# Adding the experts' outputs to X by one-hot matmuls in PSUM instead of scatter-adds to DRAM

**Trace summary.** How to read it: one execution, slowest core, us unless ns; L and a number is a source line. 1 busy time by engine, 2 the same in 40 slices (tenths; PEclk the granted TensorE clock), 3 DMA queues, 4 the chain that set the end, 5 groups by cost and what they waited for, 6 DMA issues and landing times. The chain is left out here.

```text
span 1621.2 us, 28725 instructions
## 1 busy us (share of the span) xinstructions
PE 1258.2 (78%) x8808; PEld 811.7 (50%) x8808; DVE 1004.7 (62%) x3462; ACT 691.5 (43%) x1587; POOL 504.7 (31%) x730
## 2 busy tenths in 40 slices
PE   7899884362799999734429987899984788779998
PEld 5677663251355555433416653566652343356665
DVE  5877766633588887666217651676664776167676
ACT  6787870021677777301103554322221475522221
POOL 4544331272356655504624543000003330010000
PEclk9999995585699999856755997899995699889999
DMA  3000004022899999330254310000005431000001
GB/s 124 1 1 0 1 1 123 11 33 36 249 281 275 274 263 270 87 94 17 33 112 121 102 43 7 11 20 19 19 15 106 102 91 43 2 16 20 19 19 36
DMA packets 143339, 125.56 MB, mean 77 GB/s; under 512 B 12355, under 2 KB 137622, under 8 KB 143222
## 3 DMA queue, kind: packets, MB, share of 16 engines
q1 hardware_dynamic: 137590, 119.91, 27.6%
q0 software_dynamic: 5632, 4.20, 1.9%
HBM read 68.17 MB, written 54.00 MB: 75 GB/s over the span
## 5 line engine op out<-in xcount | busy, mean ns | idle before, releaser
L1590 DVE TENSOR_REDUCE a_nmax<-a_ps_n 128x2 f32<-128x512 f32 (+1 forms) x256 | 150.3, 619 | 75.1 <-PE a_ps_n L1396 42.3
L1904 ACT ACTIVATE f_act_h<-f_ps_a 128x512 f32<-128x512 f32 x136 | 81.2, 597 | 270.0 <-PE f_ps_a L1876 270.0
L1926 DVE SCALAR_TENSOR_TENSOR X<-f_ps_y,f_gate,X 128x128 f32<-128x128 f32 x544 | 153.1, 344 | 43.9 <-PE f_ps_y L1888 42.2
L1888 PEld LDWEIGHTS f_ps_y<-f_w,f_hT 128*128 128x128 f32 x1088 | 143.1, 193 | 74.3 <-issue 60.8
L1524 ACT ACTIVATE a_pT<-a_ps_w 128x512 f32<-128x512 f32 (+1 forms) x256 | 134.2, 545 | 99.0 <-PE a_ps_w L1381 97.6
L1170 POOL TENSOR_SCALAR a_sneg<-a_sneg,a_nmax 128x256 f32<-128x256 f32 x128 | 125.7, 984 | 99.1 <-DVE a_nmax L1080 99.0
L1888 PE MATMUL f_ps_y<-f_w,f_hT 128*128 128x128 f32 x1088 | 145.2, 277 | 9.9 <-DVE f_hT L1918 9.9
L1876 PE MATMUL f_ps_a<-f_zT,f_w 128*128 128x512 f32 x272 | 143.1, 609 | 0.0
L1877 PE MATMUL f_ps_b<-f_zT,f_w 128*128 128x512 f32 x272 | 141.4, 602 | 0.0
L1918 DVE TENSOR_TENSOR f_hT<-f_ps_b,f_act_h 128x512 f32<-128x512 f32 x136 | 94.1, 692 | 75.2 <-PE f_ps_b L1877 64.2
L1080 DVE CUSTOM_DVE_ANT_0 a_sneg<-a_ps_n,a_shifted 128x256 f32<-128x256 f32 x256 | 97.9, 420 | 44.9 <-PE a_ps_n L757 44.2
(11 more groups left out here) (326 smaller groups left out, 2780.2 us busy)
## 6 DMA issues: line engine op xcount, KB each, us to landing
a_scr<-a_psb SPq DMA_DIRECT2D x64, 514.0 KB, 6.1
a_shifted<-a_scr SPq DMA_DIRECT2D x64, 512.0 KB, 7.1
f_w<-in_experts SPq DMA_DIRECT2D x34, 192.0 KB, 2.4
a_stacks<-a_hi SPq DMA_DIRECT2D x32, 192.0 KB, 2.3
a_qT<-a_stacks SPq DMA_DIRECT2D x32, 192.0 KB, 3.3
a_kT<-a_stacks SPq DMA_DIRECT2D x32, 192.0 KB, 4.1
a_stacks<-a_mid SPq DMA_DIRECT2D x32, 128.0 KB, 1.9
f_wd<-in_W_down SPq DMA_DIRECT2D x4, 512.0 KB
```

The source lines that it names most:

```text
L1590: nc.vector.tensor_reduce(pair_columns(nmax[:, b % 2, it, :], quad, s), scores_bank(b, n)[:, :, 0:keys_of(it)], AX.X, ALU.max, negate=True ...
L1888: mm = nc.tensor.matmul(ps_y[c % 2][:, t, :], hT[:, c % 2, t * P:(t + 1) * P], w[:, k, 2, :], start=True, stop=True)
L1926: added = nc.vector.scalar_tensor_tensor(x, ps_y[c % 2][:, t, :], gate[:, c * CT + t, bass.ds(e + k, 1)], x, ALU.mult, ALU.add)
```

**Timings so far.**

| | before |
|---|---|
| median of 3 runs | 1624.54 us (1621.97 to 1626.0) |
| profiled execution, own time | 1623.01 us |
| its span in the trace | 1621.2 us |
| TensorE busy | 1258.2 us (78%) |
| VectorE busy | 1004.7 us (62%) |
| ScalarE busy | 691.5 us (43%) |
| GpSimd busy | 504.7 us (31%) |

**Reference program.**

```python
def _L0_ffn_ref(x, Wr, br, W_up, b_up, W_down, b_down):
    E = 8; GS = 2; F = int(128 * 4 * (2.0 / 3.0))       # F = 341
    xf = x.reshape(n_tok, h)                              # 2048 x 128
    k = n_tok // E                                        # 256
    Sm = jax.nn.softmax(xf @ Wr + br, axis=-1)
    G_t, idx_t = jax.lax.top_k(Sm.T, k)
    G = G_t.T; idx = idx_t.T
    tokens = xf[idx]
    group = jnp.arange(E) // GS
    mid = jax.nn.silu(jnp.einsum('keh,ehf->kef', tokens, W_up[group]) + b_up[group])
    out = jnp.einsum('kef,efh->keh', mid, W_down) + b_down
    return jnp.zeros_like(xf).at[idx].add(G[..., None] * out).reshape(b, s, h)

x = x + _L0_attn_a_ref(_layernorm(x), ...)
x = x + _L0_ffn_ref(_layernorm(x), ...)        # stage f0
x = x + _L0_attn_b_ref(_layernorm(x), ...)
x = x + _L0_ffn_ref(_layernorm(x), ...)        # stage f1
x = x + _L1_attn_a_ref(_layernorm(x), ...)
x = x + _L1_ffn_ref(_layernorm(x), ...)
x = x + _L1_attn_b_ref(_layernorm(x), ...)
x = x + _L1_ffn_ref(_layernorm(x), ...)
```

**Patch.** Each expert's rows get their bias and are multiplied on TensorE, as the weights of the matmul, with a float32 matrix of 128 slots by 2048 tokens that holds the slot's routing weight where the slot's token number equals the column's, and 0 elsewhere. VectorE makes one such matrix for each half of an expert (`dve_sent`). The products of all 8 experts are summed in four PSUM banks of 512 tokens (`pe_combine`), so the result is transposed; at the end ScalarE copies each bank to SBUF, TensorE turns it back, and VectorE adds it to X in SBUF. The copy of X in DRAM, the scatter-adds, the reload and the block that waits for it go. As the sums hold four banks, the experts' other products share single banks: the turned rows and the up products have one buffer in place of two. The one-hot of `dve_hot` has its token tiles innermost, and GpSimd makes the tables `slots_bf` and `tokens_f`.

```diff
...
             dve_positions(dve)
             dve_offsets(dve)
-            dve.wait_ge(reloaded, 16)
             for g in STEPS:
...
+SENT = 4
...
-        iota_bf = sb("iota_bf", [P, P], BF16)
+        slots_bf = sb("slots_bf", [P, P, TILES], BF16)
+        tokens_f = sb("tokens_f", [P, TILES, P])
...
-        weighed_bd = sb("weighed_bd", [P, 2, HALVES, DM])
-        place = sb("place", [P, TILES, E], BF16)
+        place = sb("place", [P, E, TILES], BF16)
-        hot = sb("hot", [P, 2, TILES, P], BF16)
+        hot = sb("hot", [P, 2, P, TILES], BF16)
+        sent = sb("sent", [P, SENT, TILES * P])
...
-        x_d = nc.dram_tensor(f"{stage}_x", [BATCH * SEQ, DM], F32)
         ps_x = [ps(f"ps_x{i}", [P, CT, P]) for i in range(2)]
         ps_l = ps("ps_l", [P, 512])
-        ps_h = ps("ps_h", [P, HALVES, 5])
-
-        ps_m = [[ps(f"ps_m{i}{j}", [P, 2, CAP]) for j in range(2)] if i else [ps_l[:].rearrange("p (t c) -> p t c", c=CAP),
-                ps("ps_m01", [P, 2, CAP])] for i in range(2)]
-        ps_d = ps("ps_d", [P, HALVES, DM])
+        ps_u = ps("ps_u", [P, 512])
+        ps_d = ps("ps_d", [P, 512])
+        ps_up = [ps_l[:, 0:CAP], ps_l[:, CAP:2 * CAP], ps_u[:, 0:CAP]]
+        ps_y = ps_d[:, 0:HALVES * DM].rearrange("p (h c) -> p h c", c=DM)
+        ps_h = ps_d[:, HALVES * DM:HALVES * DM + HALVES * 5]
+        ps_sum = [ps_x[1][:].rearrange("p t c -> p (t c)")] + [ps(f"ps_sum{q}", [P, CHUNK])[:] for q in range(1, CHUNKS)]
+        ps_turned = [ps_x[0][:].rearrange("p t c -> p (t c)"), ps_l[:], ps_u[:], ps_d[:]]
...
-                large.append((x_d[:, :].rearrange("(n p) c -> p n c", p=P), X[:]))
...
+                pool.wait_ge(S["loaded"], 16 * SMALL)
+                nc.gpsimd.tensor_scalar(slots_bf[:], iota[:, :, None].to_broadcast([P, P, TILES]), 0.0, None, ALU.add
+                                        ).then_inc(S["slots_set"], 1)
+                for n in range(TILES):
+                    tokens = nc.gpsimd.tensor_scalar(tokens_f[:, n, :], iota[:], float(n * P - 1), None, ALU.add)
+                tokens.then_inc(S["tokens_set"], 1)
...
-                link(nc.vector.tensor_copy(iota_bf[:], iota[:]))
...
 
         def dve_hot(dve, e):
 
+            if e == 0:
+                dve.wait_ge(S["slots_set"], 1)
             wait_if(dve, S["picked"], e - 1)
-            nc.vector.tensor_tensor(hot[:, e % 2], iota_bf[:, None, :].to_broadcast([P, TILES, P]),
-                                    place[:, :, e:e + 1].to_broadcast([P, TILES, P]), ALU.is_equal).then_inc(S["hot"], 1)
+            nc.vector.tensor_tensor(hot[:, e % 2], slots_bf[:], place[:, e:e + 1, :].to_broadcast([P, P, TILES]), ALU.is_equal
+                                    ).then_inc(S["hot"], 1)
 
         def dve_tokens(dve, e):
             dve.wait_ge(S["picked"], e + 1)
-            wait_if(dve, S["tokens"], 2 * e)
-            nc.vector.tensor_copy(sums[:], ps_h[:]).then_inc(S["sums"], 1)
+            wait_if(dve, S["tokens"], 3 * e)
+            nc.vector.tensor_copy(sums[:].rearrange("p h n -> p (h n)"), ps_h).then_inc(S["sums"], 1)
             dve.wait_ge(S["sums"], e + 1)
             nc.vector.scalar_tensor_tensor(token[:, e, :], sums[:, :, 0], float(P), sums[:, :, 1], ALU.mult, ALU.add
                                            ).then_inc(S["tokens"], 1)
+            nc.vector.scalar_tensor_tensor(token_f[:, e, :], sums[:, :, 0], float(P), sums[:, :, 1], ALU.mult, ALU.add
+                                           ).then_inc(S["tokens"], 1)
             nc.vector.tensor_reduce(weight[:, e, :], sums[:, :, 2:5], AX.X, ALU.add).then_inc(S["tokens"], 1)
+
+        def dve_sent(dve, e, half):
+            i = HALVES * e + half
+            if i == 0:
+                dve.wait_ge(S["tokens_set"], 1)
+            dve.wait_ge(S["tokens"], 3 * (e + 1))
+            wait_if(dve, S["combined"], i - SENT + 1)
+            nc.vector.tensor_scalar(sent[:, i % SENT, :], tokens_f[:].rearrange("p n c -> p (n c)"), token_f[:, e, half:half + 1],
+                                    weight[:, e, half:half + 1], ALU.is_equal, ALU.mult).then_inc(S["sent"], 1)
+
+        def dve_y(dve, e):
+            dve.wait_ge(S["down"], e + 1)
+            wait_if(dve, S["combined"], HALVES * (e - 1))
+            nc.vector.tensor_tensor(y[:, e % 2], ps_y, bd[:, e:e + 1, :].to_broadcast([P, HALVES, DM]), ALU.add
+                                    ).then_inc(S["y"], 1)
 
         def pe_slots(pe, e):
             wait_if(pe, S["sums"], e)
+            wait_if(pe, S["y"], e - AHEAD + 1)
             pe.wait_ge(S["hot"], e + 1)
             for n in range(TILES):
-                mm = nc.tensor.matmul(ps_h[:].rearrange("p h n -> p (h n)"), hot[:, e % 2, n, :],
-                                      rows[:, n, e, :, :].rearrange("p h n -> p (h n)"), start=n == 0, stop=n == TILES - 1)
+                mm = nc.tensor.matmul(ps_h, hot[:, e % 2, :, n], rows[:, n, e, :, :].rearrange("p h n -> p (h n)"),
+                                      start=n == 0, stop=n == TILES - 1)
             mm.then_inc(S["picked"], 1)
 
         def pe_transpose_xg(pe, e):
             pe.wait_ge(S[f"gather{e % GATHERS}"], 16 * HALVES * (e // GATHERS + 1))
-            wait_if(pe, S["xgT"], e - 1)
+            wait_if(pe, S["xgT"], e)
             for half in range(HALVES):
-                mm = nc.tensor.transpose(ps_x[e % 2][:, half, :], xg[:, e % GATHERS, half, :], ident[:])
+                mm = nc.tensor.transpose(ps_x[0][:, half, :], xg[:, e % GATHERS, half, :], ident[:])
             mm.then_inc(S["xg_T"], 1)
 
         def pe_expert_up(pe, e):
             pe.wait_ge(S["xgT"], e + 1)
-            wait_if(pe, S["mid"], 2 * (e - 1))
+            wait_if(pe, S["mid"], 2 * e)
             for t, (f, m) in enumerate(FT):
-                mm = nc.tensor.matmul(ps_m[e % 2][t // 2][0:m, t % 2, :], wu[:, e // 2, f:f + m], xgT[:, e % 2, :], start=True, stop=True)
+                mm = nc.tensor.matmul(ps_up[t][0:m, :], wu[:, e // 2, f:f + m], xgT[:, e % 2, :], start=True, stop=True)
                 if t > 0:
                     mm.then_inc(S["up"], 1)
 
@@ -2327,63 +2355,43 @@
             for t, (f, m) in enumerate(FT):
                 if t != 1:
                     act.wait_ge(S["up"], 2 * e + t // 2 + 1)
-                a = nc.scalar.activation(midT[0:m, e % 2, t, :], ps_m[e % 2][t // 2][0:m, t % 2, :], ACT.Silu,
-                                         bias=bu[0:m, e // 2, t:t + 1])
+                a = nc.scalar.activation(midT[0:m, e % 2, t, :], ps_up[t][0:m, :], ACT.Silu, bias=bu[0:m, e // 2, t:t + 1])
                 if t > 0:
                     a.then_inc(S["mid"], 1)
 
         def pe_expert_down(pe, e):
             pe.wait_ge(S["mid"], 2 * (e + 1))
             wait_if(pe, S["y"], e)
+            pe.wait_ge(S["sums"], min(e + AHEAD, E))
             for half in range(HALVES):
                 for t, (f, m) in enumerate(FT):
-                    mm = nc.tensor.matmul(ps_d[:, half, :], midT[0:m, e % 2, t, half * P:(half + 1) * P], wd[0:m, e, t, :],
+                    mm = nc.tensor.matmul(ps_y[:, half, :], midT[0:m, e % 2, t, half * P:(half + 1) * P], wd[0:m, e, t, :],
                                           start=t == 0, stop=t == len(FT) - 1)
             mm.then_inc(S["down"], 1)
 
-        def dve_weigh(dve, e):
-
-            for half in range(HALVES):
-                scaled = nc.vector.tensor_scalar(weighed_bd[:, e % 2, half, :], bd[:, e, :], weight[:, e, half:half + 1],
-                                                 None, ALU.mult)
-            scaled.then_inc(S["weighed"], 1)
-            dve.wait_ge(S["weighed"], e + 1)
-            dve.wait_ge(S["down"], e + 1)
-            if e >= 2:
-                dve.wait_ge(S["added"], 16 * HALVES * (e - 1))
-            for half in range(HALVES):
-                scaled = nc.vector.scalar_tensor_tensor(y[:, e % 2, half, :], ps_d[:, half, :], weight[:, e, half:half + 1],
-                                                        weighed_bd[:, e % 2, half, :], ALU.mult, ALU.add)
-            scaled.then_inc(S["y"], 1)
+        def pe_combine(pe, e, half):
+            i = HALVES * e + half
+            pe.wait_ge(S["y"], e + 1)
+            pe.wait_ge(S["sent"], i + 1)
+            for q in range(CHUNKS):
+                mm = nc.tensor.matmul(ps_sum[q], y[:, e % 2, half, :], sent[:, i % SENT, q * CHUNK:(q + 1) * CHUNK], start=i == 0,
+                                      stop=i == HALVES * E - 1)
+                if i == HALVES * E - 1:
+                    mm.then_inc(S["summed_T"], 1)
+            if i < HALVES * E - 1:
+                mm.then_inc(S["combined"], 1)
 
...
         with nc.Block() as block:
             @block.gpsimd
             def _(pool):
-                def gather(e):
-                    pool.wait_ge(S["tokens"], 2 * e + 2)
+                for e in range(E):
+                    pool.wait_ge(S["tokens"], 3 * e + 1)
```

(83 more changed lines are left out.)

**Forecast.** The expert loops were to become TensorE-bound through the float32 summing matmuls: 1624.5 + 28 (f0) + 20 (f1) - 4 (layout and copy) = 1668 us. It predicted 1667 us, 8 in 10 between 1642 and 1690, slower 90%.

**Effect.** The edit cost 4.9% of the run time.

| | before | changed |
|---|---|---|
| median | 1625.27 us (1621.97 to 1631.61, 4 runs) | 1703.57 us (1696.43 to 1717.4, 4 runs) |
| profiled span | 1621.2 us | 1699.8 us |
| ratio of times | | 1.0487 (95% interval 1.0413 to 1.0562) |

The account below looks back on a forecast made before the run.

Parts of the forecast that it names:

- The pace before: Expert loop before the change: GpSimd's gathers and scatter-adds set the pace, TensorE busy 33.1 of 64 us, about 31 idle.
- The price of the summing matmuls: Per expert-choice stage: 64 float32 matmuls of 512 columns at 0.88 to 1.02 us add 56 to 65 us, about 58.
- The waits of the new loop: New expert loop: 4 us of waits at the opening, 3 us of copy, turn and add at the end.
- A credit of 4 us a stage: New loop's 94 to 98 us, less about 4 us as the last drain goes and the clock stays high.
- The one-hot's new layout and the dropped copy: Expert-choice stages: the new one-hot layout and the copy gone from VectorE's opening may return 2 us a stage.
- The second stage saves another 8 us: Stage f1: the X reload and its block go, saving 8 us, so +20 us where f0 has +28.
- VectorE follows: Expert loop: VectorE builds two 2048-column matrices per expert, 2.28 us each, some 7.7 us per expert beside TensorE's 11.
- the loop before was taken as 64 us long: Stage f0's old expert loop, read from 318 to 382 us, the base against which 94 to 98 us was set.

**Why the prediction of +42 us was too small for a loss of +78 us.**

The main cause of the measured outcome: per stage, 64 float32 matmuls of 512 columns that add the experts' outputs keep TensorE busy for 57.5 us, and the loop they stand in had only 31.6 us of TensorE's idle time, of which 20.1 us got filled. The loop went from 58.4 to 98.4 us in the first of the two stages. With 42 of these 64 matmuls left out in each stage the first loop took 62.1 us against 100.0 in the changed kernel run beside it, 37.9 less where 42 x 0.858 = 36.0 us had been expected, and the kernel took 1633.0 us against 1700.6, about the time before the change (1628.1 on that chip).

Point by point:

- *The pace before: GpSimd's gathers and scatter-adds, with TensorE idle for 31 of 64 us.* The idle time was read rightly (31.6 us from the first down product on). No run took the scatter-adds out of the kernel before by themselves; what shows the gain is the sum of the loop, where 60.0 us of new TensorE work cost 40.0.
- *The price of the summing matmuls, 56 to 65 us a stage, about 58.* Right: 57.5 us, 0.90 us a matmul. It was taken from a stage of the same kernel that keeps TensorE full with float32 matmuls of the same size, and that was the right row. Also right was that this is more than the idle time, so that the stage turns TensorE-bound and slower.
- *The waits of the new loop: 4 us at the opening, 3 us at the end, none between.* This is the largest step that failed. The forecast had read the new order of TensorE's work but not set ScalarE's order beside it. ScalarE copies the turned rows of expert e+2 before the Silu of expert e+1, and TensorE, which used to turn those rows ahead of the down product and now turns them at the very end of its iteration, waits 1.55 us for the Silu at six of eight experts, 9.3 us a stage. With the two ScalarE instructions swapped the waits went, TensorE was busy 84.0 of 86.3 us, and the kernel took 1682.2 us instead of 1700.6. At the opening TensorE stood idle for 3.4 us between the first turned rows and the first down product, and the end took 4 us from the last summing matmul to the next stage's first.
- *A credit of 4 us a stage, as the last scatter-add's drain goes and the clock stays high.* It did not come. The forecast added up TensorE's work and its waits, and such a sum holds nothing of the old drain, so that part was taken off twice. The clock did stay high (0.97 on average in the first loop, 0.78 before), but TensorE's work other than the summing took about 29 us where it had been 26.9: nearly 2 us of turning back and 2 us of slower small products are new, and at the opening the clock was still low, where the first two down products took 2.74 and 2.93 us and the later ones 1.60.
- *The one-hot's new layout and the dropped copy return 2 us a stage.* They return 4.9 us, since the one-hot went from 2.28 to 1.22 us. But beside GpSimd's new table of 5.39 us one layernorm instruction of VectorE took 5.42 us instead of 0.34, and 3.7 us went back, and the layout's other side was left out: the 16 small matmuls that read it with a stride take 1.10 us instead of 0.55 per expert. From stage start to the first down product the two stages changed by -1.1 and -0.5 us, so 1.6 of the 4 us credited for both were there. With the table moved into the threshold search the logits came 4.0 us sooner, a cast there took 5.22 us instead of 0.17, and the kernel took 1703.1 against 1700.6 us: the stall moved along.
- *The second stage saves another 8 us, as its reload of X is waited for.* The mechanism is right and the size was off: the two loops' losses differ by 3.7 us (39.4 and 35.7). Before the change the second loop's scatter-adds were already 2 us ahead of the first's, and part of the 8 us was the barrier that every stage ends in.
- *VectorE follows, at 7.7 us an expert.* It follows, at 5 us: a 2048-column float32 matrix took 1.34 us and not the 2.28 us of the one-hot.

The sum, over both stages: 18.6 us of waits behind ScalarE, 8 us of credit for drain and clock, 4.3 us for the reload and 2.4 us for the openings make 33.3 us, and all erred to the same side. One term erred to the other: the loop before was taken as 64 us long, up to 382.0, and the next stage's first matmul started 1.9 us later, so the forecast loss was too large by some 3.8 us in both stages together. That leaves 29.5 us, and by as much the loops (+75.1 us instead of +48) and the openings fell short; terms of a microsecond each are left out, so that it comes out to the tenth is chance. The attention between the two stages, 1.6 to 3.8 us longer in two profiles of the changed kernel, and 1.3 us in the untouched stretches make most of the rest of the 36 us that were missing.

The Trainium skill, SBUF — State Buffer, section Who interferes with whom, bears on the table's stall: it says that `copy`, `cast` and `tensor_scalar` (but not the form that writes out its accumulator) can enter the modes in which VectorE uses the pair of ports that it shares with GpSimd, and that the one that comes second is then blocked for the whole instruction of the first. The trace agrees: a tensor_scalar and, with the table moved, a cast of three elements a partition took 5.42 and 5.22 us beside the table's 5.39 us. That it is the ports, and not something else that the two engines share, no run here tests.

**What to carry to other kernels.**

A scatter-add made of dense one-hot matmuls costs slots times tokens whatever is in them: price it from a stage of the same kernel that keeps TensorE full, here 0.88 to 0.90 us for each 512 float32 columns, and set it against the idle time of TensorE that the loop can really give, not all that it shows. When TensorE's order of work is changed, lay the orders of the other engines beside it, and look for an instruction that another engine must finish first and whose input TensorE makes last. Where a forecast has several small credits and no small debits, it has probably left the debits out.

**What the runs showed of the hardware.**

- Beside a GpSimd instruction of 5.39 us over 2048 elements a partition, a VectorE tensor_scalar (5.42 us in place of 0.34) and a cast of three elements a partition (5.22 us in place of 0.17) ended only when it did. VectorE's counting instructions with an accumulator ran at their 0.34 us beside GpSimd's 16 shorter ones.
- Weights read with a stride cost TensorE: with the token tile innermost in the one-hot, 16 small bf16 products take 1.10 us instead of 0.55 at full clock (165 ns for a weight load instead of 104, medians), while VectorE writes that layout in 1.22 us instead of 2.28.
- The clock of a stage that an edit does not touch can move with it. In the kernel with ScalarE's order swapped, the attention after the second expert-choice stage took 198.2 us against 186.5 in the changed kernel (and 186.5 before the change), with the same 1744 matmul records. Its windows in that kernel, and then in the changed one, show it at the lower of the two clock levels, 0.50, for 40 us, where the other ran at 0.70 on average:

```profile
1032.80:1072.80 40.00, 32.89 (x216) 16.00 (x208) 3.88 (x15) 13.51 (x34) 10.91 (x30) 0.50 0.01 2
872.80:1071.00 198.20, 158.99 (x1744) 99.66 (x1744) 89.92 (x214) 79.12 (x202) 82.71 (x209) 0.71 0.30 72
```
```profile
1060.50:1100.50 40.00, 28.20 (x213) 16.12 (x206) 10.40 (x54) 14.79 (x35) 14.78 (x35) 0.70 0.05 11
900.50:1087.00 186.50, 148.69 (x1744) 96.66 (x1744) 89.61 (x214) 79.03 (x202) 82.95 (x209) 0.78 0.32 76
```

The stage's own code is the same in both, so only its start and what ran ahead of it differ; what set the clock was not tested. A gain that is read in one stage's window can so be given back in another.
